# A stage of a layer kernel in which the first two pairs of token tiles are combined and normalised ahead of the sum and the split of M

## The chip, the cores and the metric

The program runs on one core of a Trainium2 chip. The metric is the device time of one execution in microseconds (us); the time of a version is the median of several executions. Engines are named as in the profile: PE is TensorE's matmuls, PEld its weight loads, DVE is VectorE, ACT is ScalarE, POOL is GpSimd, SP is SyncE.

## The reference

A layer on 2 sequences of 1024 tokens of width 512: a convolution with block attention, then a mixture of experts (16 experts, two for each token), then an attention over the two sequences, then the same mixture of experts again. Each part adds its result to x and takes a normalised x as its input.

```python
x = L0_attn_a_inputs
x = x + _L0_attn_a_ref(_layernorm(x, axis=-1), ...)
x = x + _L0_ffn_ref(_layernorm(x, axis=-1), ...)
x = x + _L0_attn_b_ref(_layernorm(x, axis=-1), L0_attn_b_weight_qkv, L0_attn_b_weight_proj)
x = x + _L0_ffn_ref(_layernorm(x, axis=-1), ...)
return x
```

The third line is where the change lies. Its attention runs over an axis of length 2 (the sequences): token t of sequence 0 sees only itself, so that its output is its values times the output projection, a single 512x512 matrix M applied to the normalised token. Token t of sequence 1 sees both, so a softmax over two scores is a sigmoid of their difference. The kernel therefore adds xn0 @ M to both sequences, and for sequence 1 adds what the sigmoid gives of the difference of the values.

## The kernel before

x stays in SBUF as 16 tiles of 128 tokens x 512 (`x_sb`); tile t is of sequence 0 and tile t + 8 of sequence 1. The layer is a series of blocks: convolution, attention, experts (first run), `direct_part`, `head_part`, experts (second run). All engines meet between blocks.

`direct_part` (line 1330), the block of the change, does three things in one pass. First, it finishes the first run of the experts: expert outputs lie in DRAM in slot order, and for each of 16 tiles and each of its two experts a row gather (`gather_y`, line 678, issued by POOL) fetches 128 rows of 2 KB into one of eight ring buffers `yg`, and DVE adds them to x with their weights (`add_y`, line 685). The order is by pairs: pair t is tiles t and t + 8, four gathers and four adds. Second, it makes M: the last three of eight shares are multiplied (line 1519, 12 products of 128x512) into four banks of PSUM, DVE adds what the block before had made (line 1463, tile `spare`), ACT rounds the sum to its high part M_hi (line 77) and DVE subtracts to the low part M_lo (line 82). Third, it normalises each pair, transposes xn0, xn1 and their difference, splits each into a high and a low part for the blocks that follow, and multiplies xn0 with M into `y_ps`, which DVE adds to both tiles.

Each engine has its own order, written out by hand, and waits on semaphores.

- DVE: two small tables, the sum of M (waits for the last share), the low part of M (waits for each high part), then for t = 0 to 9: `combine(t)` (4 adds, each waits for its gather), `moments(t)` (lines 1440 to 1443, statistics of the two tiles), `scales(t)` (waits for the root of ACT, then lines 1448 and 1450), and from t = 2 `add(t - 2)` (line 1456, waits for the product of pair t - 2).
- ACT: M_hi in four copies, then for t = 0 to 8: `high(t - 1)` (three copies out of PSUM), `root(t)` (line 1389), `norm(t)` (line 1397, two tiles of 128x512), `low(t - 1)` (three copies). The square root needs a table that is loaded once in this block.
- PE: the shares of M (line 1519), then for t = 0 to 8: at t = 1 a wait for the sum of M (it frees the banks), `turn(t)` (lines 1487, 1490 and 1491, the transposes), and `result(t - 1)` (lines 65 to 67, 12 products with M) with the three `rest(t)` (line 1498) between them. `rest(t)` needs `high(t)`; `result` needs `low` of its pair, and the first one M_lo.
- POOL: the 32 gathers in order; gather n from n = 8 waits for add n - 8 to free its buffer.
- SP: a wait for the last share, then five loads of 256 KB of weights for `head_part` (line 1327).

Of the kernel before, what the change touches and what calls it, by code (L numbers as in the profile page):

```python
# [11 lines left out]
ALU = mybir.AluOpType  # L12
# [6 lines left out]
KT = DM // P  # L19
# [3 lines left out]
ST = LEN // P  # L23
# [51 lines left out]
def take_hi(act, hi, src):  # L75

    return act.activation(hi, src, ACT.Copy)  # L77


def take_lo(eng, lo, src, hi):  # L80

    return eng.tensor_tensor(lo, src, hi.bitcast(F32), ALU.subtract)  # L82
# [600 lines left out]
def add_y(dve, x_sb, y, wts, t, c):  # L683

    return dve.scalar_tensor_tensor(x_sb[:, t, :], y, wts[:, 2 - c, t:t + 1], x_sb[:, t, :], ALU.mult, ALU.add)


class Shared:
# [69 lines left out]
    def root(self, act, run, lo, hi):  # L758

        act.wait_ge(*self.at(run, "var", 2 if lo else 1))  # L760
        cols = slice(GT * lo, GT * hi)
        act.activation(self.std[:, cols], self.mv[:, cols, 1], ACT.Sqrt, bias=self.eps[:, 0:1]).then_inc(self.sems["std"], 1)
# [8 lines left out]
    def norm(self, dve, t):  # L771
        out = self.xn[:, t, :] if t < GT else self.xg[:, (t - GT) % RING, :]
        dve.tensor_scalar(out, self.x_sb[:, t, :], self.mv[:, t, 0:1], self.rstd[:, t:t + 1],
                          ALU.subtract, ALU.mult).then_inc(self.sems["xn"], 1)
# [555 lines left out]
def direct_part(nc, psum, sem, x_sb, ident, xT, dT, M, raw, piece_in, entry, dram):  # L1330

    with ExitStack() as ctx:
        def buf(name, shape, dt=F32):
            return ctx.enter_context(nc.sbuf_tensor("m_" + name, shape, dt))
# [3 lines left out]
        M_hi = buf("M_hi", [P, KT, DM], F32R)  # L1338
        M_lo = buf("M_lo", [P, KT, DM], F32R)
# [8 lines left out]
        s = {n: sem("m_" + n) for n in names.split()}  # L1348
        XN0, XN1, DX = range(3)
        M_ps = [psum[:, 4 + c, :] for c in range(KT)]  # L1350
# [6 lines left out]
        def turn_ps(t, a):  # L1357

            return banks[3 * (t % 2) + a]
# [6 lines left out]
        @block.sync  # L1366
        def _(sp):

            sp.wait_ge(s["M_made"], 1)
            for p in range(RING_B):  # L1370
                load_piece_b(sp, raw, piece_in, dram, 0, p)
# [12 lines left out]
        @block.scalar  # L1384
        def _(act):
            def root(t):
                act.wait_ge(s["var"], t + 1)
                cols = slice(t, t + ST + 1, ST)
                act.activation(std[:, cols], mv[:, cols, 1], ACT.Sqrt, bias=entry.eps[:, 0:1]).then_inc(s["std"], 1)

            def norm(t):
                act.wait_ge(s["nbias"], t + 1)
                if t >= 2:
                    act.wait_ge(s["turned"], 3 * t - 3)
                for a in range(SEQS):
                    at = t + ST * a
                    act.activation(xn[:, t % 2, a, :], x_sb[:, at, :], ACT.Identity, bias=nbias[:, at:at + 1],
                                   scale=rstd[:, at:at + 1]).then_inc(s["xn"], 1)

            def high(t):  # L1400
                for a in range(3):
                    act.wait_ge(s["turned"], 3 * t + a + 1)
                    take_hi(act, into[a][0][:, :, t * P:(t + 1) * P], turn_ps(t, a)).then_inc(s["hi"], 1)

            def low(t):
                for a in range(3):
                    act.wait_ge(s["rest"], 3 * t + a + 1)
                    take_hi(act, into[a][1][:, :, t * P:(t + 1) * P], turn_ps(t, a)).then_inc(s["lo"], 1)

            for c in range(KT):  # L1410
                act.wait_ge(s["M_sum"], c + 1)
                take_hi(act, M_hi[:, c, :], M[:, c, :]).then_inc(s["M_hi"], 1)
            for t in range(ST + 1):
                if t:
                    high(t - 1)
                if t < ST:
                    root(t)
                    norm(t)
                if t:
                    low(t - 1)  # L1420

        @block.vector
        def _(dve):
            at = [0]

            def mark(ins):
                at[0] += 1
                ins.then_inc(s["vec"], 1)

            def combine(t):  # L1430
                for n in range(PER * t, PER * t + PER):
                    dve.wait_ge(*entry.slot_in(0, n % RING, X_USES[n % RING] + n // RING + 1))
                    if n % PER >= SEQS:
                        dve.wait_ge(*entry.at(0, "y_added", n - SEQS + 1))
                    add_y(dve, x_sb, yg[:, n % RING, :], entry.wts, *ORDER[n]).then_inc(entry.sems["y_added"], 1)

            def moments(t):
                dve.wait_ge(*entry.at(0, "y_added", PER * t + PER))
                for a in range(SEQS):
                    mark(dve.bn_stats(stats[:, t + ST * a, :], x_sb[:, t + ST * a, :]))  # L1440
                dve.wait_ge(s["vec"], at[0])
                mark(dve.bn_aggr(mv[:, t, :], stats[:, t, :]))
                dve.bn_aggr(mv[:, t + ST, :], stats[:, t + ST, :]).then_inc(s["var"], 1)

            def scales(t):
                dve.wait_ge(s["std"], t + 1)
                cols = slice(t, t + ST + 1, ST)
                mark(dve.reciprocal(rstd[:, cols], std[:, cols]))
                dve.wait_ge(s["vec"], at[0])
                dve.scalar_tensor_tensor(nbias[:, cols], mv[:, cols, 0], -1.0, rstd[:, cols],  # L1450
                                         ALU.mult, ALU.mult).then_inc(s["nbias"], 1)

            def add(t):
                dve.wait_ge(s["y_done"], t + 1)
                for a in range(SEQS):
                    dve.tensor_tensor(x_sb[:, t + ST * a, :], x_sb[:, t + ST * a, :], y_ps[t % Y_BANKS],
                                      ALU.add).then_inc(s["y_added"], 1)

            mark(dve.tensor_scalar(nident[:, :], ident[:, :], -1.0, None, ALU.mult))
            mark(dve.tensor_scalar(minus[:, :], ident[:, :], -1.0, None, ALU.mult))  # L1460
            dve.wait_ge(s["M_made"], 1)
            for c in range(KT):
                dve.tensor_tensor(M[:, c, :], M[:, c, :], M_ps[c], ALU.add).then_inc(s["M_sum"], 1)
            dve.wait_ge(*entry.at(0, "wts", 1))
            for c in range(KT):
                dve.wait_ge(s["M_hi"], c + 1)
                take_lo(dve, M_lo[:, c, :], M[:, c, :], M_hi[:, c, :]).then_inc(s["M_lo"], 1)
            for t in range(ST + 2):
                if t < ST:
                    combine(t)  # L1470
                    moments(t)
                    scales(t)
                if t >= 2:
                    add(t - 2)

# [472 lines left out]
```

## Time and profile before

| what | value |
|---|---|
| median of 3 runs | 1308.76 us (1308.44 to 1310.38) |
| the profiled execution | 1311.66 us |
| its span in the profile | 1309.9 us |
| mean granted clock of TensorE | 0.941 of full speed |
| busy: PE, DVE, ACT, POOL | 87%, 57%, 37%, 29% of the span |
| `direct_part` in the span | about 555 to 635 us |

Times of rows are us from the start of the span. In a timeline row come start, duration, engine, line, operation, output and inputs, the count of instructions merged into the row, and in brackets how long the engine had been idle and what released it. A row with "x4" merges four instructions back to back; its duration is that of the four together. The granted clock is a share of 2.4 GHz: 1.00 is 2.4 GHz, 0.50 is 1.2 GHz.

### The profile page before, as it was taken

The page shows a single profiled execution, that of the slowest core. Times are in us where ns is not written, and L with a number is a line of the kernel's source. Part 1 is how long each engine was busy: PE and PEld are TensorE (multiplying, and loading weights), DVE is VectorE, ACT ScalarE, POOL GpSimd, SP SyncE. Part 2 cuts the span into 40 slices and gives each one's busy share as a digit, 9 for nine tenths or more (in the row PEclk, how much of TensorE's full clock was granted, in tenths as well). Part 3 has the DMA queues.
Part 4 walks back from the last instruction along what each step waited for, and adds up shares of the span by engine and source line. Part 5 has one row for each costly group of instructions (what it writes and reads, how often), then busy time and mean ns, then how long its engine had stood idle before and what let it go on. Part 6 is the DMA issues. An engine that isn't in the chain of part 4 may idle for free. (4 is left out here: it accounts for less than half of the span.)

```text
span 1309.9 us, 19492 instructions
## 1 busy us (share of the span) xinstructions
PE 1137.8 (87%) x6370; PEld 922.9 (70%) x6370; DVE 750.4 (57%) x1384; ACT 481.7 (37%) x1236; POOL 383.0 (29%) x338
## 2 busy tenths in 40 slices
PE   6999899999987799869899999999999997379920
PEld 4887677877764589648688888888888885269910
DVE  6201656566766445458576666656666676634444
ACT  3101687878773354237421211112112103144400
POOL 3001254535330545054021321213122100255245
PEclk9999899999997889989999999999999998579975
DMA  8000020201108676464211211211021004467467
GB/s 293 1 1 33 1 81 1 80 13 67 41 20 314 199 246 211 165 179 119 81 49 33 65 35 47 65 32 51 29 65 49 9 1 157 163 205 239 178 206 255
DMA packets 57369, 133.52 MB, mean 102 GB/s; under 512 B 9799, under 2 KB 10055, under 8 KB 56144
## 3 DMA queue, kind: packets, MB, share of 16 engines
q1 hardware_dynamic: 44656, 98.98, 22.3%
q0 software_dynamic: 12640, 33.58, 8.9%
q8 instruction: 44, 0.72, 0.2%
q14 instruction: 29, 0.24, 0.1%
HBM read 101.06 MB, written 39.32 MB: 107 GB/s over the span
## 5 line engine op out<-in xcount | busy, mean ns | idle before, releaser
L1734 DVE SCALAR_TENSOR_TENSOR x_sb<-psum,h_small,x_sb 128x512 f32<-128x512 f32 x256 | 191.7, 749 | 15.3
L935 POOL DMA_INDIRECT f_xg<-xn,f_idx x94 | 98.5, 1047 | 171.2 <-DVE f_idx L1096 91.3
L1271 PE MATMUL psum<-f_gu,f_xT 128*128 x752 | 107.3, 289 | 0.7 <-issue 0.2
L548 POOL TENSOR_TENSOR a_prob<-a_prob,a_rsum 128x512 f32<-128x512 f32 x64 | 66.6, 1041 | 139.9 <-DVE a_rsum L478 139.9
L65 PE MATMUL psum<-h_q_hi,b_xT_hi 128*128 128x512 f32 x256 | 101.5, 396 | 1.6 <-DVE h_q_lo L82 1.6
L1271 PEld LDWEIGHTS psum<-f_gu,f_xT 128*128 128x128 f32 x752 | 97.6, 203 | 5.3 <-issue 3.5
L67 PE MATMUL psum<-h_q_hi,b_xT_lo 128*128 128x512 f32 x256 | 100.0, 391 | 0.0
L66 PE MATMUL psum<-h_q_lo,b_xT_hi 128*128 128x512 f32 x256 | 99.8, 390 | 0.0
L412 ACT ACTIVATE a_prob<-a_prob,a_shift 128x128 f32<-128x128 f32 x256 | 99.4, 397 | 0.7 <-DVE a_shift L481 0.2
L992 ACT ACTIVATE f_xT<-psum 128x512 f32<-128x512 f32 x94 | 55.9, 595 | 85.8 <-PE psum L1256 85.6
L1671 ACT ACTIVATE h_small<-h_small 128x4 f32<-128x4 f32 x64 | 13.1, 204 | 198.8 <-DVE h_small L1723 198.8
L1721 DVE TENSOR_TENSOR spare<-psum,spare 128x512 f32<-128x512 f32 x64 | 44.3, 692 | 69.5 <-PE psum L67 69.5
L1256 PE MATMUL psum<-ident,f_xg 128*128 128x128 f32 x376 | 62.0, 292 | 22.4 <-ACT f_xT L992 13.8
L1256 PEld LDWEIGHTS psum<-ident,f_xg 128*128 128x128 f32 x376 | 49.9, 151 | 35.8 <-issue 14.9
L631 PE MATMUL psum<-a_probT,a_vo 128*128 128x128 f32 x512 | 70.2, 280 | 4.4 <-ACT a_probT L403 2.3
L631 PEld LDWEIGHTS psum<-a_probT,a_vo 128*128 128x128 f32 x512 | 62.3, 191 | 10.9 <-ACT a_probT L403 10.6
L1150 DVE COPY f_yo<-psum 128x512 f32<-128x512 f32 x94 | 62.2, 685 | 12.9 <-PE psum L1297 12.2
L65 PE MATMUL psum<-c_xnT_hi,c_w_hi 128*128 128x512 f32 x144 | 58.2, 404 | 2.7 <-DVE c_xnT_lo L82 2.7
L82 POOL TENSOR_TENSOR h_kv_lo<-f_raw,h_kv_hi 128x512 fp32r<-128x512 f32 x14 | 17.8, 1294 | 143.6 <-ACT h_kv_hi L77 143.6
L67 PE MATMUL psum<-c_xnT_hi,c_w_lo 128*128 128x512 f32 x144 | 57.7, 401 | 0.0
L66 PE MATMUL psum<-c_xnT_lo,c_w_hi 128*128 128x512 f32 x144 | 57.5, 400 | 0.0
L82 DVE TENSOR_TENSOR f_hT_lo<-psum,f_hT_hi 128x512 fp32r<-128x512 f32 (+1 forms) x24 | 16.3, 680 | 70.2 <-ACT f_hT_hi L77 70.1
(232 smaller groups left out, 2806.0 us busy)
## 6 DMA issues: line engine op xcount, KB each, us to landing
y<-f_yo SPq DMA_DIRECT2D x94, 256.0 KB, 2.3
f_raw<-in_wB SPq DMA_DIRECT2D x80, 256.0 KB, 2.7
f_raw<-in_wpT SPq DMA_DIRECT2D x8, 1024.0 KB, 5.4
f_yo<-in_down SPq DMA_DIRECT2D x16, 512.0 KB, 5.0
f_gu<-in_gate_up SPq DMA_DIRECT2D x8, 896.0 KB, 9.5
xn<-f_xg SPq DMA_DIRECT2D x24, 256.0 KB, 3.0
out<-x_sb SPq DMA_DIRECT2D x8, 512.0 KB, 4.3
x_sb<-in_x SPq DMA_DIRECT2D x3, 1024.0 KB, 12.6
```

Of the source, the lines that this page charges most:

```text
L65: pe.matmul(out, w_hi, x_hi, start=first, stop=False)
L66: pe.matmul(out, w_hi, x_lo, start=False, stop=False)
L67: return pe.matmul(out, w_lo, x_hi, start=False, stop=last)
L412: act.activation(p, p, ACT.Exp, bias=shift[:, u % 2, m:m + 1], scale=SCALE_A, accum_out=sums[:, u % 2, m:m + 1]).then_inc(s["exp_done"], 1)
L548: pool.tensor_tensor(p, p, rsum[:, u % 2, :].unsqueeze(2).broadcast_to([P, HPS, P]), ALU.mult).then_inc(s["normed"], 1)
L631: ins = pe.matmul(out_ps[b % 2][:, 0:P], vo[:, t % 4, m * W:(m + 1) * W], probT[:, t % 2, m * P:(m + 1) * P], start=c == 0 and m == 0, sto ...
L935: pool.indirect_dma_start(out=xg[:, j % RING, :], out_offset=None, in_=xn_d, in_offset=bass.IndirectOffsetOnAxis(ap=idx[:, j:j + 1].bitcas ...
L992: act.activation(xTs[:, j % XT, :], xt_ps[j % 2], ACT.Copy).then_inc(s["xTs"], 1)
L1150: dve.tensor_copy(yo[:, j % STORES, :], y_ps[j % 3]).then_inc(s["yo"], 1)
L1256: ins = pe.transpose(xt_ps[j % 2][:, k * P:(k + 1) * P], xg[:, j % RING, k * P:(k + 1) * P], ident[:, :])
L1271: ins = pe.matmul(gu_ps[q % 2][:, j % QUAD, :], xTs[:, j % XT, k * P:(k + 1) * P], gu[:, ds(expert[j], 1), k * PAIR:(k + 1) * PAIR].squeez ...
L1734: dve.scalar_tensor_tensor(xt, psum[:, 4 + r, :], prob[:, t % 2, r:r + 1], xt, ALU.mult, ALU.add).then_inc(s["o_added"], 1)
```

## The change

DVE and ACT get another order in `direct_part`; PE, POOL and SP keep theirs, and no instruction is added or taken away. DVE combines pair 0 and normalises it (`combine`, `moments`, `scales`), combines pair 1 and takes its moments, and only then adds up M; `scales(1)` follows, then the low parts of M, then pair 2. ACT takes the root and the norm of pair 0 first, then M_hi, then `high(0)`, and so on as before.

```diff
+            root(0)
+            norm(0)
             for c in range(KT):
                 act.wait_ge(s["M_sum"], c + 1)
                 take_hi(act, M_hi[:, c, :], M[:, c, :]).then_inc(s["M_hi"], 1)
-            for t in range(ST + 1):
-                if t:
-                    high(t - 1)
+            for t in range(1, ST + 1):
+                high(t - 1)
                 if t < ST:
                     root(t)
                     norm(t)
-                if t:
-                    low(t - 1)
+                low(t - 1)
```

```diff
-            dve.wait_ge(s["M_made"], 1)
-            for c in range(KT):
-                dve.tensor_tensor(M[:, c, :], M[:, c, :], M_ps[c], ALU.add).then_inc(s["M_sum"], 1)
+            def sum_M():
+                dve.wait_ge(s["M_made"], 1)
+                for c in range(KT):
+                    dve.tensor_tensor(M[:, c, :], M[:, c, :], M_ps[c], ALU.add).then_inc(s["M_sum"], 1)
+
+            def low_M():
+                for c in range(KT):
+                    dve.wait_ge(s["M_hi"], c + 1)
+                    take_lo(dve, M_lo[:, c, :], M[:, c, :], M_hi[:, c, :]).then_inc(s["M_lo"], 1)
+
             dve.wait_ge(*entry.at(0, "wts", 1))
-            for c in range(KT):
-                dve.wait_ge(s["M_hi"], c + 1)
-                take_lo(dve, M_lo[:, c, :], M[:, c, :], M_hi[:, c, :]).then_inc(s["M_lo"], 1)
             for t in range(ST + 2):
                 if t < ST:
                     combine(t)
                     moments(t)
+                    if t == 1:
+                        sum_M()
                     scales(t)
+                    if t == 1:
+                        low_M()
                 if t >= 2:
                     add(t - 2)
```

## Rows read from the trace of the kernel before

**Rows 1.** Windows: length, busy PE, PEld, DVE, ACT, POOL, clock, DMA share, GB/s

```profile
577.00:635.00 58.00, 52.99 (x312) 44.88 (x312) 40.48 (x85) 38.76 (x71) 23.70 (x22) 0.96 0.37 105
```

**Rows 2.** Timeline of DVE, entry of the stage

```profile
567.24 2.48 DVE L1463 TENSOR_TENSOR spare<-spare,psum 128x512 f32<-128x512 f32 x4 [11.77 <-PE psum L1519]
569.63 2.49 DVE L82 TENSOR_TENSOR m_M_lo<-spare,m_M_hi 128x512 fp32r<-128x512 f32 x4
572.04 2.73 DVE L685 SCALAR_TENSOR_TENSOR x_sb<-m_yg,f_wts,x_sb 128x512 f32<-128x512 f32 x4
...
584.02 2.73 DVE L685 SCALAR_TENSOR_TENSOR x_sb<-m_yg,f_wts,x_sb 128x512 f32<-128x512 f32 x4
```

**Rows 3.** Timeline of ACT, entry of the stage and one later copy

```profile
567.96 2.42 ACT L77 ACTIVATE m_M_hi<-spare 128x512 fp32r<-128x512 f32 x4 [20.23 <-DVE spare L1463]
570.40 1.28 ACT L1389 ACT_TABLE_LOAD   x1
576.41 0.30 ACT L1389 ACTIVATE f_std<-f_mv,f_eps 128x2 f32<-128x2 f32 x1 [4.73 <-DVE f_mv L1443]
...
587.00 0.60 ACT L77 ACTIVATE m_x0T_hi<-psum 128x512 fp32r<-128x512 f32 x1
```

**Rows 4.** Timeline of PE: turns 0, 1, 3, 5, 6 and 7

```profile
578.11 1.94 PE L1487 MATMUL psum<-ident,m_xn 128*128 128x128 f32 x8 [10.91 <-ACT m_xn L1397]
...
585.10 1.27 PE L1487 MATMUL psum<-ident,m_xn 128*128 128x128 f32 x8 [1.02 <-ACT m_xn L1397]
...
598.57 1.36 PE L1487 MATMUL psum<-ident,m_xn 128*128 128x128 f32 x8 [0.90 <-ACT m_xn L1397]
...
612.13 1.36 PE L1487 MATMUL psum<-ident,m_xn 128*128 128x128 f32 x8 [0.80 <-ACT m_xn L1397]
...
618.56 1.12 PE L1487 MATMUL psum<-ident,m_xn 128*128 128x128 f32 x8
...
625.71 1.36 PE L1487 MATMUL psum<-ident,m_xn 128*128 128x128 f32 x8 [0.81 <-ACT m_xn L1397]
```

**Rows 5.** Timeline of POOL: the first gather and the eighth

```profile
555.76 1.00 POOL L678 DMA_INDIRECT m_yg<-y,f_posi  x1 [30.50 <-POOLq L787]
...
564.87 1.00 POOL L678 DMA_INDIRECT m_yg<-y,f_posi  x1 [0.31 <-issue]
```

**Rows 6.** Tile m_yg: its instructions over the whole stage

```profile
L685 DVE SCALAR_TENSOR_TENSOR x_sb<-m_yg,f_wts,x_sb x32: 743/746/751, 572.0 to 621.7; 128x512 f32<-128x512 f32 x32
...
DMA to landing us min/median/max: 3.4/3.7/4.3
```

**Rows 7.** DMA: the gathers' packets 568.25 to 569 us; all packets 567.2 to 573.5 us

```profile
q0 software_dynamic: 1, 0.00, 0.1%
...
DMA packets 783, 1.50 MB, mean 239 GB/s; under 512 B 96, under 2 KB 96, under 8 KB 783
```

**Rows 8.** Timeline of DVE: one turn of the loop, pair 4

```profile
598.77 2.73 DVE L685 SCALAR_TENSOR_TENSOR x_sb<-m_yg,f_wts,x_sb 128x512 f32<-128x512 f32 x4
601.54 1.29 DVE L1440 BATCH_NORM_STATS2 f_stats<-x_sb 128x6 f32<-128x512 f32 x2
...
603.68 0.17 DVE L1450 SCALAR_TENSOR_TENSOR m_nbias<-f_mv,f_rstd 128x2 f32<-128x2 f32 x1
604.96 1.28 DVE L1456 TENSOR_TENSOR x_sb<-x_sb,psum 128x512 f32<-128x512 f32 x2 [1.12 <-PE psum L67]
606.17 2.73 DVE L685 SCALAR_TENSOR_TENSOR x_sb<-m_yg,f_wts,x_sb 128x512 f32<-128x512 f32 x4
```

**Rows 9.** Windows of half a microsecond around changes of the granted clock

```profile
551.00:551.50 0.50, 0.07 (x1) 0.00 (x0) 0.46 (x1) 0.00 (x0) 0.00 (x0) 1.00 1.04 381
554.50:555.00 0.50, 0.00 (x0) 0.00 (x0) 0.00 (x0) 0.00 (x0) 0.00 (x0) 0.83 0.00 0
571.50:572.00 0.50, 0.00 (x0) 0.00 (x0) 0.50 (x2) 0.18 (x1) 0.00 (x0) 0.90 0.92 315
582.00:582.50 0.50, 0.50 (x5) 0.50 (x5) 0.00 (x0) 0.00 (x0) 0.27 (x1) 0.86 0.64 254
```

## The prediction

> **What bounds the kernel now.** I read the windows by stage first. In the loop of the stage PE is busy 52.99 of 58 us [rows 1], so the loop is close to what PE can do; the hole is in front of it. The timeline of PE shows turn(0) beginning at 578.11 after 10.91 us of nothing [rows 4]. Then the timelines of DVE and ACT say what PE waits for. DVE waits 11.77 us for the last share of M, to 567.24, adds M, takes its low part and only at 572.04 begins the adds of pair 0, which it then does without a stop [rows 2]. POOL had issued its eight gathers at 555.76 to 564.87, one each 1.30 us [rows 5], and a gather lands 3.4 to 4.3 us after its issue [rows 6], so that the data of pair 0 lay ready some eight microseconds before they were used. That DVE did nothing while they did is the time that the change is after.
>
> The order of the loop must be read too, since it decides what of an earlier start lasts. Turns 3 and 5 stand 13.56 us apart, and each follows a wait for ACT; turn 6 comes 6.43 after turn 5 with no idle time before it, and turn 7 comes 7.15 later, again after a wait [rows 4]. So one pair waits for a ring through two engines and the next for PE alone. The ring: turn(t), product of pair t - 1, add(t - 1), combine(t + 2), statistics, root, norm, turn(t + 2). Its rows: add at 604.96 (6.39 after turn 3), combine at 606.17 (1.21 later), turn 5 at 612.13 (5.96 later) [rows 4, 8]; together 13.56.
>
> **The change, step by step.** No instruction comes or goes; DVE and ACT are reordered, and everything else moves with them.
>
> Pair 0. The fourth gather is issued at 555.76 + 3 x 1.30 = 559.66 [rows 5]; with 3.9 to the start of its add (between the median 3.7 and the longest 4.3 [rows 6]) the last add starts at 563.6. The statistics start 0.8 after it (2.77 after the first of four adds, whose pitch is 0.66) and the bias is issued 2.14 after that [rows 8], so 566.5. From there to the turn are 5.96 - 4.91 = 1.05 [rows 4, 8]: turn(0) starts at 567.6, where M's last product ended at 567.2 [rows 2]. It was 578.11. ACT's table load of 1.28 stood after M_hi and was covered by a wait of 4.73 [rows 3]; now it stands at the front, where ACT has nothing to do until 565.9. I cost it at nothing, at either place.
>
> Pair 1. The eighth gather, issued at 564.87, is on time if it lands by 568.8 (again 3.9). The DMA rows bear this out more closely than the range: after 568.25 one packet of the gathers is left, beside the weights that SP starts at 567.2 [rows 7]. Adds from 566.6, the last one at 568.8, statistics at 569.6. The moments are 1.5 of the 2.14 (the rest is the way to ACT and back), so the sum of M starts at 571.1, 3.9 later than now, and no wait for M is left in it.
>
> M and the queue behind it. On ACT M_hi ends 570.38 - 567.24 = 3.14 after the sum's start [rows 2, 3], at 574.2. Behind it stand high(0), three copies of 0.60 [rows 3] that overlap a little, 1.5, and the root of pair 1 at 575.6; until then DVE sits in scales(1), 2.0 idle after its 2.4 of sums. That is the price of the new order. Root, reciprocal and bias to 576.1, turn(1) 1.05 later at 577.15; it was 585.10, so 7.95 are won here. DVE takes the low part of M in 2.41 (569.63 to 572.04 [rows 2]), from 576.2, and combine(2) starts at 578.6 instead of 584.02: 5.4 won. M_lo is complete at 578.7, and the product of pair 0, which needs it, comes 2.8 after turn(1), at 580.
>
> POOL is not edited, yet eight gathers move: gathers 8 to 15 were held until the first adds, and now go at 566.2 to 575.3, in one train with the first eight. DVE wants them from 578.6 on. Cost nothing, their cover being 578.6 - (570.1 + 4.3) = 4.2 us for gather 11. SP's five loads start at the same 567.2 and their weights are used only after 635.
>
> The loop. Every start of it is moved ahead, by no less than 5.4 and no more than 7.95, so with equal durations the end gains something between. By the ring: the add of pair 0 is ready on DVE at 578.6 + 4.98 = 583.5 and its product at 577.15 + 6.3 = 583.4. Turn(2) follows combine(2) by 5.96: 584.5. Turn(3) is the later of 583.5 + 1.21 + 5.96 = 590.7 and 584.5 + 6.43 = 591.0. So the ring that binds is now the one through the even turns: turn(4) 598.1, turn(6) 611.7, and turn(7) 6.43 behind it, at 618.1. It was 625.71 [rows 4]. **Sum: 7.6 us won.** After the stage I cost nothing either way: all engines meet at its end, and what was loaded ahead for the next block was loaded 60 us before its use.
>
> The profiled execution took 1311.66 us for a span of 1309.9; less 7.6 that is 1304.1. It stood 2.9 above the median of the runs, so the forecast against the median is 1308.76 - 7.6 = **1301.2 us**.
>
> Bounds. With landings of 3.4 the statistics of pair 1 start at 569.1 (568.3 + 0.8), and 0.5 more is won. With landings of 5.3, one more than the longest here, pair 1 and all behind it come 1.4 later, so 6.2 are left. The adds are 743 to 751 ns with POOL's gathers beside them or not [rows 6].
>
> **TensorE's clock** is the one term that I can't settle. PE idles from the end of turn(0), 570.4, to the first rest product at 574.8, 4.4 us. In the trace of before the granted clock fell twice: inside 554.5 to 555.0, with PE idle since 551.07, and inside 571.5 to 572.0, idle since 567.2; that is after 3.8 and 4.7 us [rows 4, 9]. It came back near 582.1, 4.0 us after turn(0) began. In the new order turn(0) itself meets a full clock, as PE has just ended M. I take it that the clock stays at 2.4 GHz through the shorter hole, and price the other case as a rival. The Trainium skill (TensorE: Matmul & The Clock Gate, Part 1) calls 1.2 GHz the default of an idle array, released only by sustained activity; by it the hole before turn(1) is the weak spot of this change. The rows agree with it in kind.
>
> **Rivals.**
>
> 1. The clock falls in that hole. Eight transposes took 1.94 at 0.50 and 1.27 at 1.00 [rows 4], 0.7 more, so at most 2.0 more for the 24 products of turn(1). The product of pair 0 then ends at 585.4 instead of 583.4, DVE waits for it, turn(3) starts at 585.4 + 1.21 + 5.96 = 592.6, and turn(7) two times 13.56 later at 619.7. Won: 6.0, so 1302.8 us. For it: a hole of 3.8 was enough once. Against it: PE works on both sides of this one, and not on half of its old length.
>
> 2. Gathers and DVE exclude each other. In the new order DVE's adds, sums and low copies (both inputs in SBUF) run from 566.6 to 578.6 beside eight gathers of 1.0 us [rows 5]. If each held DVE for its whole length, 8 us would go and the time is 1309.2 us, no change. Against it: the adds vary by 8 ns over 32 with and without gathers beside them [rows 6]. The Trainium skill (SBUF — State Buffer, Who interferes with whom) says that an instruction of VectorE with two SBUF inputs contends with one of GpSimd that reads SBUF, and the second to start waits for the first. No row shows such a wait.
>
> 3. Slower: the transfers crowd. Place: the DMA engines from 568.5. Ahead of gather 11 there are now five loads and four gathers of 256 KB, 2.36 MB. If they moved slower than 133 GB/s, gather 11 would land after 568.5 + 17.7 = 586.2, 7.6 later than DVE wants it, and from there on the kernel is slower; at 120 GB/s it lands at 588.2, 2.0 later still: 1310.8 us. Against it: between 567.2 and 573.5 the loads alone ran at 239 GB/s [rows 7], by which gather 11 lands at 578.4, just in time. At 190 GB/s it would be 2.3 late, and the kernel gains 5.3 (1303.5); this is the milder form, and likelier.
>
> 4. The change does less than it says, because something in the loop with a clock of its own (POOL, DMA) sets the pace, and the lead is worn off by turn 7. Against it: POOL needs 4 x 1.30 = 5.2 for a pair and the loop 6.8. It would give 1304 to 1308.
>
> **Chances.** The sum as it stands 0.50; rival 1 0.30; the milder crowding and rival 4 0.10, of which 0.08 still gain over 0.2%; rival 2 0.05; slower 0.03; 0.02 for what I don't see, equally on both sides. A measurement of this kernel can tell about 0.2%, 2.6 us, from no change. Faster 0.88, same 0.08, slower 0.04. The range goes from the full gain with the fastest landings and a low median (1308.44 - 8.1, and 0.2 for the runs) to the fallen clock together with late landings and a high median: 1300.1 to 1305.2 us.
>
> **What the profile after would show.** Turn(0) near 567.6 at full clock; the sum of M near 571; one stop of DVE of some 2 us before scales(1); turn(1) near 577.2, combine(2) near 578.6 with no stop inside for a gather; turns pairwise 13.56 apart; turn(7) near 618.1; the next block's span unchanged. A granted clock of 0.50 in turn(1) points to rival 1; adds longer than 0.75, or sums of M longer than 2.5 for four, to rival 2; DVE waiting for DMA in combine(2), to rival 3. The forecast is wrong if turn(7) comes less than 5 us sooner, or if the blocks after this one change their length by more than one.

## The result, and the profile after

Twenty executions of each version: the kernel before had a median of 1313.39 us (1307.15 to 1317.59), the changed one 1306.09 us (1303.32 to 1310.30). The ratio is 0.995, with a 95% interval of 0.9939 to 0.9962, so the change makes the kernel faster by 5.0 to 8.0 us. The three executions shown with the kernel before (1308.44 to 1310.38) lay low in this spread. The profiled execution of the changed kernel took 1305.57 us for a span of 1303.7, against 1311.66 and 1309.9.

DVE's timeline at the entry of the stage, changed kernel (start, duration, line, and in brackets the idle time before; line 1464 is the sum of M, 1463 before); it answers to [rows 2]:

```profile
558.97 0.75 DVE L685 SCALAR_TENSOR_TENSOR x_sb<-m_yg,f_wts,x_sb 128x512 f32<-128x512 f32 x1 [3.82 <-DMA m_yg<-y,f_posi]
...
563.16 0.75 DVE L685 SCALAR_TENSOR_TENSOR x_sb<-m_yg,f_wts,x_sb 128x512 f32<-128x512 f32 x1 [0.67 <-DMA m_yg<-y,f_posi]
...
568.90 0.75 DVE L685 SCALAR_TENSOR_TENSOR x_sb<-m_yg,f_wts,x_sb 128x512 f32<-128x512 f32 x1 [0.55 <-DMA m_yg<-y,f_posi]
...
571.17 2.45 DVE L1464 TENSOR_TENSOR spare<-spare,psum 128x512 f32<-128x512 f32 x4
575.96 0.17 DVE L1448 RECIPROCAL f_rstd<-f_std 128x2 f32<-128x2 f32 x1 [2.34 <-ACT f_std L1389]
...
576.24 2.49 DVE L82 TENSOR_TENSOR m_M_lo<-spare,m_M_hi 128x512 fp32r<-128x512 f32 x4
578.64 2.73 DVE L685 SCALAR_TENSOR_TENSOR x_sb<-m_yg,f_wts,x_sb 128x512 f32<-128x512 f32 x4
...
585.23 1.28 DVE L1456 TENSOR_TENSOR x_sb<-x_sb,psum 128x512 f32<-128x512 f32 x2 [1.52 <-PE psum L67]
```

The eight adds of two pairs now fall into the time in which DVE waited for M. The new stop, 2.34 us ahead of the scales of pair 1, is there, and so is one that the sum did not have: 1.52 us ahead of the first add of a product. PE's timeline says why; it answers to [rows 4] (the transposes of line 1487 have line 1495 here, M's products line 1527, the rest products line 1506):

```profile
554.78 13.42 PE L1527 MATMUL psum<-f_raw,f_xn 128*128 128x512 f32 x24 [4.02 <-PEq L787]
568.04 1.04 PE L1495 MATMUL psum<-ident,m_xn 128*128 128x128 f32 x8
...
574.82 0.79 PE L1506 MATMUL psum<-m_x0T_hi,m_minus 128*128 128x512 f32 x1 [3.95 <-ACT m_x0T_hi L77]
...
577.32 1.94 PE L1495 MATMUL psum<-ident,m_xn 128*128 128x128 f32 x8 [0.73 <-ACT m_xn L1397]
...
585.26 1.03 PE L1495 MATMUL psum<-ident,m_xn 128*128 128x128 f32 x8
...
619.51 1.36 PE L1495 MATMUL psum<-ident,m_xn 128*128 128x128 f32 x8 [0.79 <-ACT m_xn L1397]
```

Turn 1 took 1.94 us for its first eight transposes: the clock was at 1.2 GHz. Turn 7 came at 619.51. In the windows (the clock is the third number from the end) the fall is at 574.25, 3.4 us after PE's last work at 570.9; the two falls of [rows 9] came after 3.8 and 4.7 us. The first line below is from before the fall:

```profile
573.50:574.00 0.50, 0.00 (x0) 0.00 (x0) 0.12 (x1) 0.50 (x2) 0.50 (x1) 1.00 0.98 352
574.00:574.50 0.50, 0.00 (x0) 0.00 (x0) 0.00 (x0) 0.50 (x2) 0.43 (x1) 0.75 1.08 369
...
633.00:634.00 1.00, 1.00 (x4) 0.81 (x3) 0.00 (x0) 0.00 (x0) 0.00 (x0) 0.50 0.77 258
```

The last line is from the start of the next block. There too the clock fell, at 632.3, half a microsecond after work had begun again behind 3.0 us without any, and the products ran at half rate:

```profile
631.83 0.50 PE L65 MATMUL psum<-b_dT_hi,h_kv_hi 128*128 128x512 f32 x1 [3.03 <-DVE h_kv_lo L82]
...
632.92 0.63 PE L65 MATMUL psum<-b_dT_hi,h_kv_hi 128*128 128x512 f32 x1
```

In the first profile of before the same hole of 3.0 us was passed at full clock. From turn 7 to the first transposes of keys (the first PE instructions after the next block's first 24 products) it was 18.0 us there and 19.5 here.

### The profile page after: what moved, and what is told of

It is laid out like the page before. It is cut to its first block and busy times, and to the rows that moved or that the text cites. A ratio compares the mean times of both kernels' runs of the same rounds, so it can differ in the third digit from the quotient of the medians.

```text
span 1303.7 us, 19492 instructions
## 1 busy us (share of the span) xinstructions
PE 1141.8 (88%) x6370; PEld 926.8 (71%) x6370; DVE 750.3 (58%) x1384; ACT 481.7 (37%) x1236; POOL 384.1 (29%) x338
## 5 line engine op out<-in xcount | busy, mean ns | idle before, releaser
L1256 PE MATMUL psum<-ident,f_xg 128*128 128x128 f32 x376 | 62.3, 293 | 22.1 <-ACT f_xT L992 13.3
L631 PEld LDWEIGHTS psum<-a_probT,a_vo 128*128 128x128 f32 x512 | 62.3, 191 | 10.9 <-ACT a_probT L403 10.6
```

What stands on the lines that cost most here:

```text
L631: ins = pe.matmul(out_ps[b % 2][:, 0:P], vo[:, t % 4, m * W:(m + 1) * W], probT[:, t % 2, m * P:(m + 1) * P], start=c == 0 and m == 0, sto ...
L1256: ins = pe.transpose(xt_ps[j % 2][:, k * P:(k + 1) * P], xg[:, j % RING, k * P:(k + 1) * P], ident[:, :])
```

## The experiments

All times "in the stage" are counted from the first product of M (554.78 in the listing above), since executions reach it at different times. The table is put together from each version's timelines, one execution of each, in us; "8th add" is the last add of pair 1 (a dash where it comes after M), and "keys" is the first transpose of keys in the next block.

```
version         M's products  8th add  sum of M  turn 1  turn 7  7 to keys  start to keys
before             12.10         -      12.14    30.00   70.61    17.96      88.57
r2_before          13.38         -      13.42    31.86   72.48    19.23      91.71
changed            13.42       14.12    16.39    22.54   64.73    19.50      84.23
r1_after           13.42       14.27    16.54    22.69   64.84    19.48      84.32
r1_fill            13.26       14.15    16.42    22.57   64.58    19.52      84.10
r1_one             12.23         -      12.27    23.13   65.56    19.53      85.09
r1_v1              11.92       14.43    17.43    21.16   63.04    20.54      83.58
r2_fill            12.15       14.24    16.51    22.66   63.48    20.59      84.07
r2_ends            13.24       14.21    16.48    22.63   64.65    17.94      82.59
r2_all             12.23       14.37    17.37    20.84   64.55    17.75      82.30
r3_before_warm     10.54         -      10.58    28.54   69.14    17.92      87.06
r3_after_warm      10.54       16.63    18.90    25.04   67.83    19.51      87.34
r3_best            10.54       16.51    18.78    24.94   65.82    17.69      83.51
r3_best2           10.54       16.51    19.51    22.99   65.11    17.72      82.83
r4_warm_late       10.54       14.23    16.50    22.65   65.54    19.49      85.03
r4_after_late      12.06       14.02    16.29    22.43   65.05    19.54      84.59
r4_best            11.95       14.39    16.67    22.81   63.70    17.70      81.40
r4_best_late       10.54       13.99    16.26    22.41   63.30    17.66      80.96
```

**The changed kernel again (r1_after).**

> The changed kernel once more, beside the three others on the same chip. Theory A (the start of the loop is moved ahead by 7.6 us and a fallen TensorE clock takes some 1.7 back): ratio to the kernel before 0.995, turn 1 at 0.50 of the clock (eight transposes in 1.9 us), turn 7 about 64.7 us after the stage's first instruction. Theory B (the level of a run moves by several us for reasons outside the stage, and the stage itself gains all of the 7.6): turn 7 at 63.3 us after the first instruction in some executions, with turn 1 at full clock.

Ratio 0.994 (0.9918 to 0.9963); the stage repeats the first profile within 0.15 us in every column, fallen clock included. It goes with theory A; a single further profile can't rule out the executions of theory B.

**PE kept at work through the hole: r1_fill, then r2_fill.** "Fillers" are products into a free bank that nobody reads; the output stays what it was.

```diff
                 if t < ST:
                     turn(t)
+                if t == 0:
+                    for k in range(4):
+                        pe.matmul(psum[:, 3, :], entry.xn[:, k, 0:P], entry.xn[:, k, :], start=True, stop=True)
```

> The changed kernel, and on PE four more fp32 products of 128x512 into a free bank right after turn 0, whose results nobody reads; they fill the 4 us in which PE waits for the high parts. Theory A: the clock does not fall, turn 1's eight transposes take 1.3 us instead of 1.9, the product of pair 0 ends some 1.7 us sooner, DVE's wait before the first add of products (1.5 us) is gone, turn 7 comes 63.2 to 63.5 us after the stage's first instruction instead of 64.7, and the time is 0.1% under that of the changed kernel. Rival (DVE alone sets the pace through combine 2, the clock is hidden): turn 7 does not move, the time is the same.

This one missed. The fillers ran, and yet:

```profile
574.00:576.00 2.00, 1.48 (x3) 0.56 (x3) 0.30 (x3) 1.63 (x4) 1.39 (x3) 1.00 1.04 402
576.00:577.00 1.00, 0.00 (x0) 0.01 (x1) 1.00 (x3) 0.94 (x2) 0.74 (x1) 1.00 1.05 414
577.00:578.00 1.00, 0.98 (x5) 1.00 (x6) 1.00 (x3) 1.00 (x3) 0.00 (x0) 0.50 0.88 279
```

The clock fell at 577.0, after a last idle microsecond and 0.7 before it. The clock had not been held, so the run decided nothing about what the fall costs (ratio 0.9935, 0.9911 to 0.9959). r2_fill puts half a product more after turn 0 and one behind the rest products; this is the second of the two:

```diff
+                if t == 0:
+                    pe.matmul(psum[:, 3, 0:512], entry.xn[:, 0, 0:P], entry.xn[:, 0, 0:512], start=True, stop=True)
```

> The changed kernel with PE kept at work in both idle stretches of the stage's entry: four and a half unread fp32 products after turn 0, one after the rest products, so that less than 1 us in all is left idle. The first filling (four products, none after the rests) left 1.0 us before turn 1 and the clock fell there all the same. Theory A: now it stays, turn 1's eight transposes take 1.3 us, DVE's wait for the first product shrinks from 1.5 to under 0.2, turn 7 comes 63.2 to 63.5 us after the stage's first instruction instead of 64.7 to 64.8. Rival (fillers don't hold the clock in this place at all): 1.9 us again and 64.6.

```profile
575.77 1.02 PE L1548 MATMUL psum<-f_xn 128*128 128x512 f32 x2
576.96 1.27 PE L1495 MATMUL psum<-ident,m_xn 128*128 128x128 f32 x8 [0.17 <-ACT m_xn L1397]
```

Turn 1 at full clock, turn 7 at 63.48, 1.25 sooner than in the changed kernel and within what theory A gave. The other profiles of the same order bear the size out: from turn 1 to turn 7 the table gives 40.8 to 40.9 us in the four whose turn 1 met the full clock (r2_fill, r3_best, r4_best, r4_best_late), and 42.0 to 42.9 where it met the fallen one. The time, 1305.13 us and ratio 0.9925 (0.990 to 0.995), can't be told from the changed kernel's. In this execution the head of the next block took 1.1 us more (20.59 to the keys), so that only 0.2 us of the 1.25 was left there.

**Only pair 0 ahead (r1_one).**

```diff
                     moments(t)
-                    if t == 1:
-                        sum_M()
                     scales(t)
-                    if t == 1:
-                        low_M()
+                    if t == 0:
+                        sum_M()
+                        low_M()
```

> Only the first pair goes ahead of M, the second stays behind it (ACT keeps the order of the changed kernel). The first pair's data are there 5 us before M's last share, those of the second only after it. Theory A: combine 2 starts 1.5 us sooner than in the changed kernel (577.2), turn 1 0.8 later (578.0) and behind a hole on PE of over 5 us, thus at half clock; through the ring turn 7 comes 0.5 to 1.2 us later than in the changed kernel, ratio to before 0.995 to 0.996. Rival (each of the two pairs brings half of the gain): turn 7 3 us or more later, ratio 0.998.

Turn 7 at 65.56, 0.8 later than with both pairs; ratio 0.9962 (0.9946 to 0.9978). The first pair alone brings most of the gain. The second leaves DVE less to do behind M, but M's own chain starts 4 us later for it.

**Pair 1 normalised ahead of M's high part (r1_v1).** DVE: scales(1) before the sum of M. ACT:

```diff
             root(0)
             norm(0)
+            root(1)
+            norm(1)
+            high(0)
             for c in range(KT):
                 act.wait_ge(s["M_sum"], c + 1)
                 take_hi(act, M_hi[:, c, :], M[:, c, :]).then_inc(s["M_hi"], 1)
-            for t in range(1, ST + 1):
+            low(0)
+            for t in range(2, ST + 1):
```

> The changed kernel with the root and norm of pair 1, and the high parts of pair 0, ahead of the high part of M on ACT, and the scales of pair 1 ahead of the sum of M on DVE: the 2.3 us in which DVE waits inside scales 1 go. Theory A: turn 1 starts near 575.6 instead of 577.3, PE's hole before the rest products shrinks from 4.0 to about 3.2 us, combine 2 starts near 578.1 (0.5 sooner, now behind M_hi), and turn 7 comes 1.5 to 2 us sooner than in the changed kernel if the clock stays, 0.4 if it falls. Rival (the wait in scales 1 is the whole cost and its 2.3 us return in full at combine 2): combine 2 at 576.3.

Turn 1 was 1.4 sooner and turn 7 1.7, though the clock fell (the eight transposes took 1.91). I had expected that much only for a clock that stays, so the forecast of the size was luck. Here the clock was back at 2.4 GHz 2.1 us after turn 1 began, against 3.8 us in the changed kernel. The wait of 2.34 us is gone, but 1.17 came back as a wait for M_hi ahead of the low parts and the sum of M started 1.0 later, so combine 2 was only 0.4 sooner (23.5, from 23.9); the rival gave 21.5 and falls. Ratio 0.9937 (0.9915 to 0.996).

**The kernel before against itself (r2_before).**

> The kernel before, unchanged, timed against itself. In the one profile of before, the clock stayed at 2.4 GHz through PE's 3.0 us of idle time at the start of the next block (first products there at 638); in three of four changed kernels it fell there and the 24 products took 1.4 to 2.6 us longer. Theory C (whether it falls is drawn anew in each execution, for before as for after): ratio 1.000 within 0.002; this second profile may show either clock there, and the span of the convolution to experts blocks differs by some us from the first profile's. Theory D (the changed order causes the fall, the kernel before never has it): full clock there again.

Ratio 0.9994 (0.9973 to 1.0014). Its profiled execution, 1313.85 us, lies near the median, which the first one, 1311.66, does not. M's products took 13.38 us, the clock came back later, and the sum of M was 1.28 us later than in [rows 2]:

```profile
568.14 2.48 DVE L1463 TENSOR_TENSOR spare<-spare,psum 128x512 f32<-128x512 f32 x4 [13.06 <-PE psum L1519]
```

and at the head of the next block it had the half clock that the changed kernel has:

```profile
639.54 0.79 PE L65 MATMUL psum<-b_dT_hi,h_kv_hi 128*128 128x512 f32 x1 [3.03 <-DVE h_kv_lo L82]
640.13 0.63 PE L66 MATMUL psum<-b_dT_lo,h_kv_hi 128*128 128x512 f32 x1
```

So the kernel before can have this fall too, and theory D is out. Whether the change makes it likelier stays open. Of the profiles without fillers at that hole, all nine in the changed order have the fall (19.5 us or more in the table; the expectation's "three of four" undercounts), and one of three in the order of before. From the start of the stage to the keys the two profiles of before differ by 3.1 us (88.57, 91.71), the two of the changed kernel by 0.1.

**The hole between the blocks filled (r2_ends), and everything together (r2_all).**

```diff
+            for k in range(1):
+                pe.matmul(psum[:, 3, 0:512], entry.xn[:, 0, 0:P], entry.xn[:, 0, 0:512], start=True, stop=True)
+                pe.matmul(psum[:, 3, 0:256], entry.xn[:, 0, 0:P], entry.xn[:, 0, 0:256], start=True, stop=True)
...
+            pe.matmul(k_ps[:, 0:512], ident[:, :], x_sb[:, 0, 0:512], start=True, stop=True)
             keys_values(0, 0, 0)
```

> The changed kernel, with unread products in PE's hole between the stage and the next block: one and a half after the last product of the stage, one at the head of the next block, ahead of the wait for its first weights. Theory C: the first 24 products of the next block run at 2.4 GHz, and the way from turn 7 to the first transposes of keys is 18.0 us as in the one profile of before, not 19.4 to 19.6. Rival (that hole is set by the meeting of the engines, and fillers delay it): 18.9 or more with a full clock.

```profile
629.85 1.10 PE L1845 MATMUL psum<-x_sb,ident 128*128 128x512 f32 x2 [0.35 <-PEq L1332]
631.24 0.50 PE L65 MATMUL psum<-b_dT_hi,h_kv_hi 128*128 128x512 f32 x1 [0.29 <-DVE h_kv_lo L82]
631.57 0.40 PE L66 MATMUL psum<-b_dT_lo,h_kv_hi 128*128 128x512 f32 x1
```

17.94 us and full clock. The rival falls: the fillers delay nothing. Ratio 0.9919 (0.9894 to 0.9944).

> ACT's and DVE's order of the version with root, norm and high parts ahead of M_hi, plus four and a half fillers after turn 0, plus the fillers at the end of the stage and the head of the next block. Theory A and C together: turn 7 some 62.3 us after the stage's first instruction (63.0 there with a fallen clock), 18.0 from there to the first transposes of keys; together 3.9 us under the profile of the changed kernel. Ratio to the kernel before 0.991 to 0.993. Rival: the clock cannot be held, 0.994.

The next block gave 17.75, but turn 7 came at 64.55, not 62.3. This order starts turn 1 at 20.84 at full clock and then leaves PE 2.05 us without work before turn 2, and soon after it the clock fell:

```profile
581.85 1.36 PE L1498 MATMUL psum<-ident,m_xn 128*128 128x128 f32 x8 [2.05 <-ACT m_xn L1397]
```

```profile
583.00:584.00 1.00, 1.00 (x8) 1.00 (x7) 1.00 (x2) 1.00 (x3) 0.43 (x1) 0.67 0.77 209
```

The fall, at 583.3, is not in the hole but 1.5 us behind its end, with PE at work; that the hole brought it about is likely and not shown. The hole itself is there since DVE's combine 2 is hardly sooner. Ratio 0.9913 (0.9891 to 0.9936), the lowest of all versions. Its interval lies just below that of the changed kernel in the result and overlaps that of r1_after; the two were not timed side by side.

**M's products made faster.** Three and a half fillers at the end of the experts block hold the clock into the stage, in the kernel before and in the changed one.

```diff
+            if run == 0:
+                for n in (512, 512, 512, 256):
+                    pe.matmul(psum[:, 0, 0:n], ident[:, :], x_sb[:, 0, 0:n], start=True, stop=True)
```

> The kernel before, with three and a half unread fp32 products at the end of the experts block, where PE idles for 4 us and the clock falls before the last shares of M. Theory E (in the kernel before the slow start of M's products lies on the path, 1.8 to 3 us of it, and how much differs between executions): M's 12 products take some 10.5 us instead of 12.1 to 13.4, the sum of M starts 1.6 to 2.8 sooner after the stage's first instruction (12.1 in the first profile), and the time is 2 us (0.15%) under the kernel before, ratio 0.998 to 0.999. Rival (M is never what DVE waits for in earnest): 1.000 and the same distance.

M in 10.54 us, its sum 1.6 sooner than in [rows 2] and 2.8 sooner than in r2_before; turn 7 is 1.5 and 3.3 sooner. Ratio 0.9969 (0.9952 to 0.9986), a little more gain than expected. In the kernel before the clock with which M starts lies on the path.

> The changed kernel with the same fillers at the end of the experts block. Theory E: its DVE works on pairs 0 and 1 while M is multiplied and wants M only 16.4 us after the stage's first instruction, against an end of M after 10.5 to 13.4; so faster products bring at most the 0.0 to 0.5 us by which turn 0 waits for PE, and nothing at the sum of M: turn 7 at 64.4 to 64.8 us, ratio to before 0.994 to 0.995, as without. Rival: the same 2 us as in the kernel before.

Neither. Turn 7 came at 67.83, 3.1 later than in the changed kernel (the ratio, 0.996, 0.9945 to 0.9975, can't tell the two versions apart). Of the 3.1 us 2.5 are the eighth gather's, which was late:

```profile
570.99 0.75 DVE L685 SCALAR_TENSOR_TENSOR x_sb<-m_yg,f_wts,x_sb 128x512 f32<-128x512 f32 x1 [2.47 <-DMA m_yg<-y,f_posi]
```

```profile
564.79 1.00 POOL L678 DMA_INDIRECT m_yg<-y,f_posi  x1 [0.30 <-issue]
```

```profile
564.93 2.25 SPq L1330 DMA_DIRECT2D f_raw<-in_wB  x5
```

The gather was issued at 564.79. The end of M, three microseconds sooner than in the changed kernel, let SP issue its five loads of 256 KB at 564.93, and the gather's add started 6.2 us after the issue. In the changed kernel that took 3.8 (565.09 to 568.90), and the loads went out 3.15 us behind the gather:

```profile
565.09 1.00 POOL L678 DMA_INDIRECT m_yg<-y,f_posi  x1 [0.30 <-issue]
```

```profile
568.24 2.94 SPq L1327 DMA_DIRECT2D f_raw<-in_wB  x5
```

The Trainium skill (DMA: Bandwidth & Descriptors, Issuing engines are not separate DMA queues) says that DMAs of SP and of GpSimd run on the same 16 engines and interleave; this trace agrees, 2.4 us of delay for 1.3 MB beside it.

> The changed kernel's order with all fillers: end of experts, after turn 0, after the rest products, end of the stage, head of the next block. Turn 7 at 63.3 to 63.5 us after the stage's first instruction, 18.0 from there to the first transposes of keys: 2.7 us under the profile of the changed kernel in these two stretches. Ratio to before 0.991 to 0.992. Rival (one filled hole moves the fall to the next one): full clock in one of the two stretches alone, 0.993.

> ACT's and DVE's order with root, norm and high parts ahead of M_hi, with all fillers, among them two after the product of pair 0, where the clock fell in the last version of this kind since PE waited 2.0 us for pair 2. Turn 3 then 36 us after the first instruction (37.4 there), turn 7 at 62.3 to 63.0, 18.0 to the keys. Ratio to before 0.990 to 0.991. Rival (combine 2 binds at 27 us and the way from it is fixed): turn 7 at 63.0, level with or above r3_best's by less than 0.5.

Both held the clock in the next block (17.69 and 17.72) and both had the eighth add at 16.51, 2.4 us later than in the changed kernel, so turn 7 came at 65.82 and 65.11. Both expectations missed, for the cause that r3_after_warm had shown. Ratios 0.9949 (0.9932 to 0.9966) and 0.9936 (0.9913 to 0.9959).

**The loads held back.**

```diff
             sp.wait_ge(s["M_made"], 1)
+            sp.wait_ge(*entry.at(0, "y_added", 8))
             for p in range(RING_B):
```

> The changed kernel with the fillers at the end of the experts block, and SP's five loads of weights held until the eighth add is done (they are needed 65 us later). Theory F (loads let go by an early end of M delay the eighth gather): its add starts 14.1 to 14.4 us after the stage's first instruction again, not 16.6; the sum of M at 16.4; turn 7 at 64.2 to 64.8 (67.8 without the hold). Rival (the fillers themselves cost the time): 16.6 and 67.8 again.

The loads went out after the eighth add (567.55 against 566.72), and that add was back at 14.23:

```profile
566.72 0.75 DVE L685 SCALAR_TENSOR_TENSOR x_sb<-m_yg,f_wts,x_sb 128x512 f32<-128x512 f32 x1 [0.49 <-DMA m_yg<-y,f_posi]
```

```profile
567.55 2.23 SPq L1330 DMA_DIRECT2D f_raw<-in_wB  x5
```

Theory F is shown: same fillers, same early M, and the add 2.4 us sooner by the hold alone. Turn 7, 65.54, is later than the 64.8 I gave as the limit; turn 1's transposes took 1.94, and turn 2 came 8.6 after turn 1 where it is 7.9 in the changed kernel, as the clock came back later. Ratio 0.9947 (0.9929 to 0.9966).

> The changed kernel with the loads held in the same way and no fillers. Theory F: M ends at 12 to 13.4 us, when the eighth gather has nearly landed, so nothing or up to 0.3 us is won at its add; turn 7 at 64.4 to 64.8, ratio 0.994 to 0.995. Rival (the loads disturb the changed kernel always): 0.5 us or more sooner at the eighth add.

The add at 14.02, 0.1 sooner than in the changed kernel and 0.2 to 0.4 sooner than in the four others of its family whose M ended at 11.9 to 12.2 and whose loads were not held (r1_v1, r2_fill, r2_all, r4_best): the loads do little to the changed kernel as it stands. Turn 7 at 65.05 and ratio 0.996 (0.9943 to 0.9978) are both a little above what I gave.

> The changed kernel with fillers after turn 0, after the rest products, at the end of the stage and at the head of the next block, none ahead of M. Theories A and C add up: turn 7 at 63.4 to 63.6 us, 18.0 from there to the first transposes of keys, 2.6 us less than the profile of the changed kernel in the two stretches; ratio to before 0.990 to 0.992. Rival: one hole filled lets the clock fall in another, sum of both stretches under 1.5 us.

> All fillers of r3_best with the loads held. Theory F: the eighth add at 14.1 to 14.4 us (16.5 in r3_best), turn 7 at 63.2 to 63.5 (65.8 there), 18.0 to the keys; ratio 0.990 to 0.992. Rival: 65.8 again.

The stretches add up. From the start of the stage to the keys r4_best needs 81.40 us and r4_best_late 80.96, 2.8 and 3.3 less than the changed kernel. The timed ratios, 0.9937 (0.9913 to 0.9961) and 0.994 (0.992 to 0.996), are no better than the changed kernel's within their intervals and miss the 0.990 to 0.992 that I expected. So I have versions that are shorter in the trace of this stretch, and no measurement that says that the whole kernel is.

## Why the prediction was right and wrong

**The level was wrong, and with it the range.** The step that failed is "the forecast against the median is 1308.76 - 7.6". The difference came out near the forecast, 7.3 us between the medians and 5.0 to 8.0 by the ratio's interval, but I took the median of three executions for the level of the kernel. For that level the range had 0.3 us (and 0.2 for the runs) below, and above some 1.0 over the worst sum, 1308.76 - 4.6, of which I gave no working. Over 20 executions the kernel before is at 1313.39, 4.6 higher, and spreads over 10 us. 1306.09 lies 0.9 above my range; 7.6 less than 1313.39 would have been 1305.8. I had seen a profiled execution 2.9 above the median and used it only to shift the sum. What goes with the level shows in the lists of executions: over the 17 of the kernel before that were timed beside r1_after, time and mean granted clock go together (correlation -0.85, 0.8 us for each 0.001 of the clock; 0.943 at the shortest, 1308.74 us, 0.936 at 1318.70). Over the 20 of the changed kernel the same two figures are -0.57 and 0.3. That is a correlation, and what moves the level, and why the first three executions lay low, stays open; which holes the clock falls in was read only in the profiled executions.

**The entry was right to half a microsecond.** Forecast and trace: last add of pair 1 568.8 and 568.90; sum of M 571.1 and 571.17; the stop ahead of scales(1) 2.0 and 2.34; turn 1 577.15 and 577.32; combine 2 578.6 and 578.64. Turn 0 was 0.4 later (568.04), as M's products took 13.42 and not 12.1; this cost nothing, being covered.

**The clock was the wrong choice of two.** "I take it that the clock stays" failed. Rival 1 was what happened: it gave turn 7 at 619.7, and 619.51 came. Turn 1's 24 products took 4.40 us to the product behind them, where they take 2.81 at full clock in r2_fill: 1.6 more, and my ceiling was 2.0. At turn 7 the rival had 1.6 and r2_fill puts the fall at 1.25. The rows did speak for it: a hole of 3.8 us had sufficed once, and mine was 4.4. The Trainium skill (TensorE: Matmul & The Clock Gate, Part 1) has an idle array fall back to 1.2 GHz by default. The holes of 3.9 to 4.5 us at the entry of the stage agree: in each of them the clock fell, or within 0.3 us behind it. r1_fill goes further, a fall after idle times of 0.7 and 1.0 us, and there the measurement decides.

**"After the stage I cost nothing either way" failed at the next block's head.** The profiled change lost 1.5 us there to a clock that had not fallen in the first profile of before. The kernel before can have that loss as well (r2_before), but all nine profiles in the changed order without fillers there have it, so the step is not saved by the second profile. The sign that I had set, a change of more than one microsecond in the blocks behind, did not show it: from turn 7 to the end both first profiles need 684.2 us, as 1.5 less behind the keys made up for the head. The parts behind the keys took 664.7 to 666.2 us in the first two profiles of either version, so that is within their spread.

**That 7.3 came so near 7.6 is in part luck.** Between the two profiles that the sum speaks of, turn 7 came 5.9 us sooner from the start of the stage (6.2 from the start of the span), not 7.6, and the keys 4.3. Against r2_before, which reached M's end 1.3 later and turn 7 1.9 later than the first profile, turn 7 is 7.75 sooner and the keys 7.5. The sum had neither the fall of the clock, which takes from the gain, nor the executions of before in which M ends late, which add to it; how the 20 executions divide between the two kinds is not known.

**Rivals 2 to 4.** The adds stayed at 0.75 beside the gathers, and the four sums of M took 2.45: no exclusion. Combine 2 ran without a stop for a gather: no crowding there. But crowding was real at the eighth gather, and I had not seen what kept it away: the slow end of M. r3_after_warm shows that the margin there was a matter of 3 us of M. Of rival 4 nothing is seen: turn 1 was 7.5 sooner than in the first profile of before and turn 7 5.9, and the fall accounts for most of the 1.6 between. With the clock held the loop ran as the sum had it, 40.8 us from turn 1 to turn 7 in r2_fill against 40.95, and with the even turns as those that wait; in the changed kernel it is the odd ones, as rival 1 has it.

## What to carry to other kernels

Fill an engine's wait for a late operand with the work whose data are already there, and then write the queue behind the moved work out instruction by instruction: here that gave every start of the entry within 0.5 us, and missed what came behind the clock's fall by 1.4. Ask of every hole that is left on PE whether the clock will stay through it, and price the fall in the sum. Before an absolute time is forecast, take the spread of executions from more than three; for a kernel with many idle holes on PE it can exceed the effect, and only the ratio of versions timed side by side is to be trusted. When something ahead of a wait is made faster, ask which transfers that wait was holding back: an earlier end of M let 1.3 MB of loads in front of the one gather that DVE needed.

## What the runs showed of the hardware that I had not expected

The granted clock fell with PE idle for only the last 1.0 us, after three products behind an idle 0.7 (r1_fill), while a hole of 3.0 us between the blocks was passed at full clock in the first profile of before and not in r2_before. A fall can also come when PE is at work again: 0.5 us after the first product at the head of the next block (changed kernel, 632.3), 1.5 us after the start of turn 2 (r2_all, 583.3). M's twelve products, the same instructions, took 10.54, 11.9 to 12.2 or 13.2 to 13.4 us in these profiles, by whether the clock held into them and when it came back. The time from a gather's issue to its add went from 3.8 to 6.2 us with five loads of 256 KB issued 0.14 us behind it.
